# Expert layers with the inner channels on partitions: weights stationary, fetched per block into a ring of eight

## The chip, the core and the metric

The kernel runs on one core of one Trainium2 chip. A core has a matrix engine (TensorE, PE in the profile, its weight loads PEld), a vector engine (VectorE, DVE), an engine for activations and copies (ScalarE, ACT), GpSimd (POOL) and SyncE (SP), which issues most of the DMA transfers. Each engine works through its own queue in order and waits on semaphores that the others raise. The metric is the device time of one execution in microseconds, less is better.

## What is computed

One transformer block on 128 sequences of 64 tokens of width 128, all in float32. The first half is a layer norm, a cross attention with 16 heads and rotary tables, and a gated residual. The second half, in which the change lies, is a mixture of eight experts with two chosen per token:

```python
xt = layernorm(x).reshape(-1, 128)                  # 8192 tokens
logits = xt @ gate_w.T + gate_b
top_v, top_i = top_k(logits, 2)
h0 = einsum('td,ehd->eth', xt, w0) + b0[:, None, :]  # 256 inner channels per expert
h1 = einsum('td,ehd->eth', xt, w1) + b1[:, None, :]
act = h0 * silu(h1)
out_all = einsum('eth,edh->etd', act, w2) + b2[:, None, :]
out = (softmax(top_v)[:, :, None] * take(out_all, top_i)).sum(1)
x = x + tanh(g_ffn) * out
```

## The kernel before

**Stages.** The attention half goes over 64 tiles of 128 tokens, in a software pipeline that every engine follows step by step (`steps`). At its end GpSimd scatters each token's normed row, once for each of its two experts, to the HBM table `rows_by_expert`, in which every expert has its own region. VectorE then works out a list of blocks: 128 rows of one expert each, 136 blocks in all, sorted by expert. With the inputs of this case the eight experts have 11, 10, 35, 12, 28, 20, 11 and 4 blocks, 131 in all; the last 5 are padding and count as the last expert's.

**The block stage** (`block_steps`, `block_step`, lines 616 to 897) runs the experts. Step k of a lap of eight works on five blocks at once, at distances 0 to 4 (`ROWS_T`, `HIDDEN`, `GLU`, `ACT_T`, `RESULT`). For one block:

- SP loads its 128 rows from HBM into one of eight slots of `rows` (L440).
- PE transposes them (L625), ACT copies the transpose out of PSUM (L745).
- PE multiplies with the rows stationary and the 512 inner channels of w0 and w1 moving, one matmul (L642). The tokens are on the partitions of the result, so the bias is a row.
- DVE adds the bias row `b01`, 512 wide (L1158). ACT takes silu of one half (L758). DVE multiplies the halves (L1153).
- PE transposes the product in two halves (L633), ACT copies them out (L750), PE multiplies by w2 in two accumulating matmuls (L658).
- DVE adds the bias b2 (L1172), ACT multiplies by the routing weight (L762), GpSimd scatters the block to `results_by_slot` (L888).
- In between DVE copies the block's target indices and routing weights out of the slot (L1145, L1146), which frees the slot for SP.

All weights of the eight experts stay in SBUF (`w01`, `w2`); the program reads a block's expert from a number per lap, on PE and DVE (`lap_word`), and computes an offset into them. PE goes through one step as transpose, two transposes, the wide matmul, the two matmuls with w2.

**SP's queue.** SP runs ahead of the others by up to eight blocks. Its program for a lap of eight blocks (`load_blocks`) is twice: read four row numbers of `blk_row_i` from SBUF into registers (`listed`, L365), then four times wait for the slot and issue the load. `listed` is a TENSOR_LOAD and, for each number, register operations and a bounds assertion:

```python
at = listed(mybir.EngineType.SP, blk_row_i, 8 * lap + quad, 4, E * REGION)
for k in range(quad, quad + 4):
    if again:
        sp.wait_ge(weight_done, 8 * lap + k - 7)
    sp.dma_start(rows[:, k, :], rows_dram[bass.ds(at[k - quad], P), :]).then_inc(r_in[k], 16)
```

**The end.** When all blocks are scattered, SP loads the results back in 16 chunks, DVE and POOL add them to x, and SP stores x.

Of the kernel before, what the change touches and what calls it, by code (L numbers as in the profile page):

```python
# [24 lines left out]
P = 128  # L25
# [25 lines left out]
ROWS_T, META, HIDDEN, GLU, ACT_T, RESULT = 0, 1, 1, 2, 3, 4  # L51
BLOCK_DRAIN = 4
# [46 lines left out]
def block(ii, k, lag):  # L99

    return 8 * ii + (k - lag)
# [9 lines left out]
def flamingo_block(nc, a, out):  # L111
    with ExitStack() as ctx:
# [7 lines left out]
        rows_dram = nc.dram_tensor("rows_by_expert", [E * REGION + P, ROW], F32, kind="Internal").ap()  # L120
        result_dram = nc.dram_tensor("results_by_slot", [2 * TOKENS, D], F32, kind="Internal").ap()
# [32 lines left out]
        w01 = sb("w01", [P, E * 2 * H])  # L154
        b01 = sb("b01", [P, E * 2 * H])
        w2 = sb("w2_sb", [P, E * 2 * D])
# [67 lines left out]
        blk_row_i = sb("blk_row_i", [P, BLOCKS], I32)  # L224

# [3 lines left out]
        hid = sb("hid", [P, 2, 2 * H])  # L229
        silu = sb("silu", [P, 2, H])  # L230
        act_sb = sb("act_sb", [P, 2, H])
# [96 lines left out]
        h_done = sem("hidden_done")  # L328
        hb_done = sem("hidden_biased")
        silu_done = sem("silu_done")  # L330
        act_done = sem("act_done")
        at_done = sem("act_turned")
        at_ready = sem("act_t_ready")
# [11 lines left out]
        W_LOADS = 2  # L345
# [42 lines left out]
        def _(sp):  # L388
# [3 lines left out]
            def load_expert(e, part):  # L392

                if part == 0:
                    sp.dma_start(w01[:, bass.ts(e, 2 * H)], a["w01"][:, bass.ts(e, 2 * H)]).then_inc(w_in2, 16)
                elif part == 1:
                    sp.dma_start(w2[:, bass.ts(e, 2 * D)], a["w2"][:, bass.ts(e, 2 * D)]).then_inc(w_in2, 16)
                elif part == 2:
                    sp.dma_start(b01[:, bass.ts(e, 2 * H)], wide(a["b01"][bass.ts(e, 2 * H)], P)).then_inc(w_in2, 16)
                elif part == 3:  # L400
                    sp.dma_start(b2[:, bass.ts(e, D)], wide(a["b2"][bass.ts(e, D)], P)).then_inc(w_in2, 16)

# [10 lines left out]
            for part in range(4):  # L413
                load_expert(0, part)
# [14 lines left out]
            sp.wait_ge(list_ready, 2)  # L429
# [45 lines left out]
        def _(pe):  # L475
# [4 lines left out]
            pe.wait_ge(setup_done, 1)  # L480

# [133 lines left out]

            pe.wait_ge(w_in2, 64 * E)
            pe.wait_ge(list_ready, 2)

            def block_step(ii, k, expert, hidden_at):
                if block_runs(ii, k, ROWS_T):  # L620
# [4 lines left out]
                    nc.tensor.transpose(ps[:, 2 + k % 2, 0:P], rows[:, k, 0:D], ident[:]).then_inc(rt_done, 1)  # L625
                if block_runs(ii, k, ACT_T):
                    j = block(ii, k, ACT_T)
                    r = (k - ACT_T) % 2
                    pe.wait_ge(act_done, j + 1)
                    if block_runs(ii, k, ACT_T + 2):  # L630
                        pe.wait_ge(at_ready, j - 1)
# [4 lines left out]
                if block_runs(ii, k, HIDDEN):  # L636
                    j = block(ii, k, HIDDEN)
                    r = (k - HIDDEN) % 2
                    pe.wait_ge(rt_ready, j + 1)
                    if block_runs(ii, k, HIDDEN + 2):  # L640
                        pe.wait_ge(hb_done, j - 1)
# [4 lines left out]
                result_at = next_at = None  # L646
                if block_runs(ii, k, RESULT):
                    result_at = nc.snap(expert(k - RESULT) * (2 * D), engines=[mybir.EngineType.PE])
                if k < 7 and block_runs(ii, k + 1, HIDDEN):
                    next_at = nc.snap(expert(k + 1 - HIDDEN) * (2 * H), engines=[mybir.EngineType.PE])  # L650
                if block_runs(ii, k, RESULT):
                    j = block(ii, k, RESULT)
                    r = (k - RESULT) % 2
                    pe.wait_ge(at_ready, j + 1)
                    if block_runs(ii, k, RESULT + 2):
                        pe.wait_ge(yb_done, j - 1)
                    for c in range(2):
                        last = nc.tensor.matmul(ps[:, 6 + r, 0:D], act_t[:, r, c, :],  # L658
                                                w2[:, bass.ds(result_at + c * D, D)], start=(c == 0), stop=(c == 1))
                    last.then_inc(y_done, 1)  # L660

                return next_at

            def lap(ii, count, words=None, ahead=False):
                words = words or last_and_this_lap(mybir.EngineType.PE, ii)
                expert, next_words = experts_near(words), (words[1], None)
# [577 lines left out]
```

## Time and profile before

| | us |
|---|---|
| median of 3 runs | 733.1 (733.04 to 734.71) |
| span of the profiled execution | 731.8 |
| attention and routing, to the first row load of the block stage | 444.6 |
| block stage, first row load to the last scatter's start | 444.6 to 690.1 |
| adding up and storing | 690.1 to 731.8 |

Over the whole span PE is busy 622.1 us (85%), DVE 595.7 (81%), ACT 517.0 (71%), POOL 484.1 (66%). The profiler counts neither SP's register work nor its issues as busy time, so SP has no share in that list. A line of the page names the source line, the engine, the operation, the tile written and the tiles read, the count, the time busy, the mean in ns of one, and the idle time of the engine ahead of it with what ended it. Matmuls are pipelined: the time that one adds to a row of them is the distance between starts, not its own length. "SPq" marks what SP's queue did.

### The profile page before, as it was taken

The page shows a single profiled execution, that of the slowest core. Times are in us where ns is not written, and L with a number is a line of the kernel's source. Part 1 is how long each engine was busy: PE and PEld are TensorE (multiplying, and loading weights), DVE is VectorE, ACT ScalarE, POOL GpSimd, SP SyncE. Part 2 cuts the span into 40 slices and gives each one's busy share as a digit, 9 for nine tenths or more (in the row PEclk, how much of TensorE's full clock was granted, in tenths as well). Part 3 has the DMA queues.
Part 4 walks back from the last instruction along what each step waited for, and adds up shares of the span by engine and source line. Part 5 has one row for each costly group of instructions (what it writes and reads, how often), then busy time and mean ns, then how long its engine had stood idle before and what let it go on. Part 6 is the DMA issues. An engine that isn't in the chain of part 4 may idle for free.

```text
span 731.8 us, 24017 instructions
## 1 busy us (share of the span) xinstructions
PE 622.1 (85%) x6346; PEld 445.3 (61%) x6347; DVE 595.7 (81%) x1971; ACT 517.0 (71%) x1405; POOL 484.1 (66%) x770
## 2 busy tenths in 40 slices
PE   1799999999999999999999405999999999999500
PEld 0567777777777777777776303666666666666300
DVE  5579999999999999999999553887888878878442
ACT  1799999999999999999997203666666666666400
POOL 6544577788888887888887771655555555546555
PEclk9999999999999999999999656999999999999855
DMA  2311212213113122121100022222222222222199
GB/s 65 99 42 29 63 44 68 64 47 75 51 58 68 43 66 65 47 84 49 36 23 28 30 73 57 80 77 74 80 72 74 76 73 76 79 68 71 45 340 319
DMA packets 63460, 54.50 MB, mean 74 GB/s; under 512 B 9757, under 2 KB 55072, under 8 KB 63409
## 3 DMA queue, kind: packets, MB, share of 16 engines
q1 hardware_dynamic: 54960, 36.95, 18.4%
q0 software_dynamic: 8448, 16.93, 6.7%
q8 instruction: 25, 0.41, 0.2%
q14 instruction: 27, 0.21, 0.1%
HBM read 32.13 MB, written 22.23 MB: 74 GB/s over the span
## 4 chain that ended last, share of the span: by engine, by line
PE 74%; DVE 7%; issue 5%; ACT 5%; DMA 4%; POOL 3%; SPq 1%; DVEq 0%; POOLq 0%; ACTq 0%
PE ps L642 16%; PE ps L495 14%; PE ps L570 8%; PE ps L658 8%; PE ps L508 6%; PE ps L552 4%; PE ps L633 4%; DMA k_bd<-results_by_slot 3%; PE ps L541 3%; PE ps L592 3%; PE ps L625 2%; POOL rows_by_expert L814 2%; PE ps L595 2%; ACT k_bd L691 1%; PE ps L598 1%
## 5 line engine op out<-in xcount | busy, mean ns | idle before, releaser
L888 POOL DMA_INDIRECT results_by_slot<-yw,home_i x136 | 133.1, 978 | 116.4 <-issue 60.9
L814 POOL DMA_INDIRECT rows_by_expert<-routed,place_i x128 | 132.3, 1033 | 33.6 <-issue 29.1
L642 PE MATMUL ps<-w,rows_t 128*128 x272 | 144.6, 614 | 0.0
L495 PE MATMUL ps<-k_bd,q_bd 128*128 128x512 f32 x256 | 125.4, 612 | 0.8 <-DVE probs L995 0.8
L658 PEld LDWEIGHTS ps<-w_sb,act_t 128*128 128x128 f32 x544 | 81.8, 191 | 64.1 <-issue 61.5
L758 ACT ACTIVATE silu<-hid 128x256 f32<-128x256 f32 x136 | 56.7, 417 | 80.3 <-DVE hid L1158 78.8
L691 ACT ACTIVATE k_bd<-k_rot,head_mask 128x256 f32<-128x256 f32 x256 | 108.4, 496 | 0.0
L1158 DVE TENSOR_TENSOR hid<-ps,b 128x512 f32<-128x512 f32 x136 | 93.9, 691 | 7.2 <-PE ps L642 2.7
L658 PE MATMUL ps<-w_sb,act_t 128*128 x544 | 82.9, 275 | 0.0
L508 PEld LDWEIGHTS ps<-ident,probs 128*128 128x128 f32 x512 | 59.9, 141 | 33.7 <-issue 32.7
L988 DVE TENSOR_REDUCE peak<-ps 128x16 f32<-128x1024 f32 x64 | 77.8, 1216 | 3.2 <-PE ps L495 2.9
L995 DVE TENSOR_TENSOR probs<-ps,peak 128x1024 f32<-128x1024 f32 x64 | 78.4, 1224 | 0.2
L570 PE MATMUL ps<-turned,by_row 128*64 128x128 f32 x1024 | 71.0, 281 | 5.0 <-ACT turned L706 4.0
L731 ACT ACTIVATE probs<-probs 128x512 f32<-128x512 f32 x128 | 72.9, 618 | 2.4 <-DVE probs L995 2.0
L1153 DVE TENSOR_TENSOR act_sb<-hid,silu 128x256 f32<-128x256 f32 x136 | 57.9, 425 | 19.8 <-ACT silu L758 15.5
L702 ACT COPY probs_t<-ps 128x512 f32<-128x512 f32 x128 | 68.1, 583 | 6.1 <-PE ps L508 5.6
L508 PE MATMUL ps<-ident,probs 128*128 128x128 f32 x512 | 66.5, 273 | 0.4 <-ACT probs L731 0.4
L625 PE MATMUL ps<-ident,rows 128*128 128x128 f32 x136 | 38.4, 282 | 31.6 <-DMA rows<-rows_by_expert 25.8
L570 PEld LDWEIGHTS ps<-turned,by_row 128*64 128x64 f32 x1024 | 56.0, 138 | 12.0 <-issue 6.5
L495 PEld LDWEIGHTS ps<-k_bd,q_bd 128*128 128x128 f32 x256 | 43.6, 190 | 32.1 <-issue 32.1
L834 POOL TENSOR_TENSOR rstd<-var_eps,minus_half 128x2 f32<-128x2 f32 x74 | 53.6, 724 | 5.8
L967 DVE TENSOR_TENSOR rope_mul<-ps,by_row 128x512 f32<-128x512 f32 x64 | 44.2, 691 | 13.4 <-PE ps L570 10.1
(148 smaller groups left out, 1331.0 us busy)
## 6 DMA issues: line engine op xcount, KB each, us to landing
rows<-rows_by_expert SPq DMA_DIRECT2D x136, 65.0 KB, 1.8
k_bd<-results_by_slot SPq DMA_DIRECT2D x16, 512.0 KB, 5.0
x_sb<-in_x SPq DMA_DIRECT2D x64, 64.0 KB
ctx_in<-in_ctx SPq DMA_DIRECT2D x64, 64.0 KB, 1.9
out<-x_sb SPq DMA_DIRECT2D x16, 256.0 KB, 4.4
results_by_slot<-yw,home_i POOLq DMA_INDIRECT x136, 2.6
w<-in_w SPq DMA_DIRECT2D x8, 256.0 KB
b<-in_b SPq DMA_DIRECT2D x8, 256.0 KB
```

What stands on the lines that cost most here:

```text
L495: nc.tensor.matmul(score_ps[:, u, :], q_bd[:, n, h, u].rearrange("p b q -> p (b q)"), k_bd[:, n, h, u].rearrange("p h k -> p (h k)"), star ...
L508: last = nc.tensor.transpose(pt_ps[:, u, j * P:(j + 1) * P], probs[:, r, u, 2 * j:2 * j + 2, :].rearrange("p h k -> p (h k)"), ident[:])
L570: last = nc.tensor.matmul(proj_ps[64 * b:64 * b + 64, 256 * turn + 128 * u:256 * turn + 128 * u + 128], w[:, turn, 64 * u:64 * u + 64], tu ...
L642: nc.tensor.matmul(ps[:, r, :], rows_t[:, r, :], w01[:, bass.ds(hidden_at, 2 * H)], start=True, stop=True).then_inc(h_done, 1)
L658: last = nc.tensor.matmul(ps[:, 6 + r, 0:D], act_t[:, r, c, :], w2[:, bass.ds(result_at + c * D, D)], start=(c == 0), stop=(c == 1))
L691: last = nc.scalar.activation(k_bd[:, (k - lag) // 2 % 2, :, :, h, :], k_rot.rearrange("p u t k -> p t u k"), ACT.Copy, scale=head_mask[:, ...
L731: nc.scalar.activation(v, v, ACT.Exp, scale=SCALE).then_inc(exp_done, 1)
L814: nc.gpsimd.indirect_dma_start(out=rows_dram, out_offset=bass.IndirectOffsetOnAxis(ap=place_i[:, r, slot:slot + 1], axis=0), in_=routed[:, ...
L888: nc.gpsimd.indirect_dma_start(out=result_dram, out_offset=bass.IndirectOffsetOnAxis(ap=home_i[:, r, :], axis=0), in_=yw[:, r, :], in_offs ...
L988: nc.vector.tensor_reduce(peak[:, r], v, AX.X, ALU.max).then_inc(peak_done, 1)
L995: nc.vector.tensor_tensor(probs[:, r], v, peak[:, r].unsqueeze(3).to_broadcast([P, 2, 8, S]), ALU.subtract).then_inc(shifted, 1)
L1158: nc.vector.tensor_tensor(hid[:, r, :], ps[:, r, :], b01[:, bass.ds(hidden_at, 2 * H)], ALU.add).then_inc(hb_done, 1)
```

## The change

The inner channels go on the partitions. The four slices of 128 channels of w0 and w1 become the stationary operand, and the block's transposed rows move (128 columns each); the result is already the transposed one that w2 needs. So the two transposes of the product and their copy on ACT are gone. The bias is now one number per partition: ACT adds b1 in the silu, from PSUM, in two instructions of 128 columns, and DVE adds b0 and multiplies in one instruction per half, from PSUM. The bias columns are made once at the start (a transposition on PE, a copy on ACT) and DVE copies a block's four columns to `b_col` in every step. The pipeline is one step shorter (`RESULT` at distance 3).

The weights no longer stay in SBUF. In the attention half SP copies them from the inputs to an HBM table `weights_by_expert`, and in the block stage SP loads each block's 128 x 768 numbers (393 KB) into a ring `wall` of eight slots, beside the block's rows. The load has a condition: it moves nothing when the slot already holds that expert, and raises its semaphore either way. For this SP reads two more lists, `blk_wall_i` (where) and `blk_new_i` (whether). PE's and SP's reads of experts change accordingly: PE needs no offsets any more and reads no lap word.

```diff
-ROWS_T, META, HIDDEN, GLU, ACT_T, RESULT = 0, 1, 1, 2, 3, 4
-BLOCK_DRAIN = 4
+ROWS_T, META, HIDDEN, GLU, RESULT = 0, 1, 1, 2, 3
+BLOCK_DRAIN = 3
+WALL = 2 * H + 2 * D
...
-                    sp.dma_start(w01[:, bass.ts(e, 2 * H)], a["w01"][:, bass.ts(e, 2 * H)]).then_inc(w_in2, 16)
+                    sp.dma_start(wall_dram[bass.ts(e, P), 0:2 * H], a["w01"][:, bass.ts(e, 2 * H)]).then_inc(w_in2, 16)
...
+            sp.dma_start(b01_rows[:], a["b01"].rearrange("(r p) -> r p", p=P)).then_inc(w_in, 16)
...
-            sp.wait_ge(list_ready, 2)
+            sp.wait_ge(list_ready, 4)
+            sp.wait_ge(w_in2, 48 * E)
...
                     at = listed(mybir.EngineType.SP, blk_row_i, 8 * lap + quad, 4, E * REGION)
+                    of = listed(mybir.EngineType.SP, blk_wall_i, 8 * lap + quad, 4, (E - 1) * P)
+                    new = listed(mybir.EngineType.SP, blk_new_i, 8 * lap + quad, 4, 1)
                     for k in range(quad, quad + 4):
                         if again:
                             sp.wait_ge(weight_done, 8 * lap + k - 7)
                         sp.dma_start(rows[:, k, :], rows_dram[bass.ds(at[k - quad], P), :]).then_inc(r_in[k], 16)
+                        if again:
+                            sp.wait_ge(y_done, 8 * lap + k - 7)
+                        sp.dma_start(wall[:, k, :], wall_dram[bass.ds(of[k - quad], P), :],
+                                     cond=new[k - quad]).then_inc(wall_in[k], 16)
...
+            nc.tensor.transpose(ps[:, 0, 0:4 * E], b01_rows[:], ident[0:4 * E, 0:4 * E]).then_inc(b_turned, 1)
+            pe.wait_ge(b_cols_done, 1)
...
-                    for c in range(2):
-                        last = nc.tensor.transpose(ps[:, 4 + r, c * P:(c + 1) * P],
-                                                   act_sb[:, r, c * P:(c + 1) * P], ident[:])
-                    last.then_inc(at_done, 1)
...
-                    nc.tensor.matmul(ps[:, r, :], rows_t[:, r, :], w01[:, bass.ds(hidden_at, 2 * H)],
-                                     start=True, stop=True).then_inc(h_done, 1)
...
+                    pe.wait_ge(wall_in[q], 16 * (ii + (k - HIDDEN) // 8) + 16)
+                    if block_runs(ii, k, HIDDEN + 2):
+                        pe.wait_ge(act_done, j - 1)
+                    for w, done in ((1, h1_done), (0, h0_done)):
+                        for c in range(2):
+                            last = nc.tensor.matmul(ps[:, 2 * r + w, c * P:(c + 1) * P],
+                                                    wall[:, q, w * H + c * P:w * H + (c + 1) * P],
+                                                    rows_t[:, r, :], start=True, stop=True)
+                        last.then_inc(done, 1)
...
-                    nc.scalar.copy(act_t[:, r].rearrange("p c t -> p (c t)"),
-                                   ps[:, 4 + r, 0:2 * P]).then_inc(at_ready, 1)
...
-                    nc.scalar.activation(silu[:, r, :], hid[:, r, H:2 * H], ACT.Silu).then_inc(silu_done, 1)
...
+                    act.wait_ge(h1_done, j + 1)
+                    act.wait_ge(b_col_done, j + 1)
+                    if block_runs(ii, k, HIDDEN + 2):
+                        act.wait_ge(act_done, j - 1)
+                    for c in range(2):
+                        nc.scalar.activation(silu[:, r, c, :], ps[:, 2 * r + 1, c * P:(c + 1) * P], ACT.Silu,
+                                             bias=b_col[:, (k - HIDDEN) % 8, 2 + c:3 + c]).then_inc(silu_done, 1)
...
+                    nc.vector.tensor_copy(b_col[:, q, :], b01_cols[:, bass.ds(columns_at, 4)]).then_inc(b_col_done, 1)
...
+                    for c in range(2):
+                        last = nc.vector.scalar_tensor_tensor(
+                            act_t[:, r, c, :], ps[:, 2 * r, c * P:(c + 1) * P], b_col[:, (k - GLU) % 8, c:c + 1],
+                            silu[:, r, c, :], ALU.add, ALU.mult)
+                    last.then_inc(act_done, 1)
```

In the built program, SP's queue in the loop over laps reads before, from the loop's head on ("ISA" rows are register operations and assertions; L365 is `listed`):

```order
L443 ISA
L365 TENSOR_LOAD blk_row_i
L365 ISA x8
L439 REGISTER_ALU
L440 ISA [waits weight_copied]
L440 DMA rows<-rows_by_expert 128x130
```

Now, in the same place and right behind the unchanged read of `blk_row_i` (L370 is `listed`, L448 and L451 are the two loads):

```order
L370 REGISTER_ALU
L370 TENSOR_LOAD blk_wall_i
L370 ISA x8
L370 REGISTER_ALU
L370 TENSOR_LOAD blk_new_i
L370 ISA x8
L447 REGISTER_ALU
L448 ISA [waits weight_copied]
L448 DMA rows<-rows_by_expert 128x130
L451 ISA [waits y_done]
L451 DMA wall<-weights_by_expert 128x768
```

Two lists of four numbers stand ahead of each four blocks' loads that were not there, and behind every load of rows stands a load of weights with register operations of its own and a wait for the block eight back. In the loop that makes six lists and sixteen loads for eight blocks, where there were two and eight.

PE's queue, one step of the block stage, before:

```order
L625 MATMUL ps<-ident,rows 128x128 [waits rows_t_ready,rows_in1]
L633 MATMUL ps<-ident,act_sb 128x128 [waits act_t_ready,act_done]
L633 MATMUL ps<-ident,act_sb 128x128
L642 ISA [waits hidden_biased,rows_t_ready]
L642 MATMUL ps<-w,rows_t 128x512
L648 ISA
L658 ISA [waits y_biased,act_t_ready]
L658 MATMUL ps<-w_sb,act_t 128x128
```

And now:

```order
L635 MATMUL ps<-ident,rows 128x128 [waits rows_t_ready,rows_in4]
L644 MATMUL ps<-wall,act_t 128x128 [waits y_biased,act_t_ready]
L644 MATMUL ps<-wall,act_t 128x128
L652 REGISTER_ALU
L658 MATMUL ps<-rows_t,wall 128x128 [waits act_t_ready,expert_in3,rows_t_ready]
L658 MATMUL ps<-rows_t,wall 128x128 x3
```

The transposes of the product are gone, the matmuls with w2 stand ahead of the hidden layer, and the hidden layer is four matmuls of 128 columns that wait for the weights' load as well (`expert_in3`, a slot of the ring).

## Rows read from the trace of the kernel before

**Rows 1.** Windows: stretch, its us, busy of each engine (x), clock, DMA share, GB/s.

```profile
405.00:440.00 35.00, 5.64 (x37) 4.09 (x36) 18.30 (x79) 2.75 (x6) 26.22 (x34) 0.54 0.17 54
440.00:466.00 26.00, 19.29 (x82) 11.82 (x83) 13.81 (x49) 11.65 (x39) 7.08 (x8) 0.77 0.26 65
500.00:560.00 60.00, 57.60 (x307) 39.55 (x305) 48.41 (x167) 39.11 (x136) 33.81 (x35) 1.00 0.26 73
```

**Rows 2.** Timeline, one step of the block stage, PE, DVE and ACT.

```profile
577.75 0.61 PE L658 MATMUL ps<-w_sb,act_t 128*128 x4
578.05 0.69 DVE L1158 TENSOR_TENSOR hid<-ps,b 128x512 f32<-128x512 f32 x1
578.20 0.27 PE L625 MATMUL ps<-ident,rows 128*128 128x128 f32 x1
...
578.52 1.02 PE L642 MATMUL ps<-w,rows_t 128*128 x2
...
578.77 0.42 ACT L758 ACTIVATE silu<-hid 128x256 f32<-128x256 f32 x1 [0.50 <-DVE hid L1158]
...
579.23 0.42 DVE L1153 TENSOR_TENSOR act_sb<-hid,silu 128x256 f32<-128x256 f32 x1 [0.17 <-ACT silu L758]
579.38 0.61 PE L658 MATMUL ps<-w_sb,act_t 128*128 x4
...
579.68 0.69 DVE L1158 TENSOR_TENSOR hid<-ps,b 128x512 f32<-128x512 f32 x1
```

**Rows 3.** SP's waits over the whole span: us in total, times, longest.

```profile
SPq L440 <- DVE weight L1146: 91.5, 93, 2.7
```

**Rows 4.** SP's timeline at the stage's start, merged: first start, length, count of issues.

```profile
444.59 1.94 SPq L440 DMA_DIRECT2D rows<-rows_by_expert  x4
```

```profile
444.59 5.37 SPq L440 DMA_DIRECT2D rows<-rows_by_expert  x8
```

```profile
444.59 7.53 SPq L440 DMA_DIRECT2D rows<-rows_by_expert  x9
```

**Rows 5.** By source line, SP's register work and issues: ns min/median/max.

```profile
L365 SPq FUSED_REGOPS  x160: 51/147/177, 422.4 to 664.7; - x160
L365 SPq TENSOR_LOAD <-blk_row_i x34: 296/300/485, 443.1 to 663.6; - x34
L439 SPq ALU_OP  x112: 33/37/41, 451.5 to 666.8; - x112
L440 SPq DMA_DIRECT2D rows<-rows_by_expert  x136: 332/333/359, 444.6 to 670.7; - x136
```

**Rows 6.** The page, DMA issues: count, KB each, median us to landing.

```profile
rows<-rows_by_expert SPq DMA_DIRECT2D x136, 65.0 KB, 1.8
k_bd<-results_by_slot SPq DMA_DIRECT2D x16, 512.0 KB, 5.0
```

**Rows 7.** Groups by line of the block stage: busy us, mean ns, idle before.

```profile
L1153 DVE TENSOR_TENSOR act_sb<-hid,silu 128x256 f32<-128x256 f32 x136 | 57.9, 425 | 19.8 <-ACT silu L758 15.5 <-issue 2.9
L758 ACT ACTIVATE silu<-hid 128x256 f32<-128x256 f32 x136 | 56.7, 417 | 80.3 <-DVE hid L1158 78.8 <-issue 1.5
L762 ACT ACTIVATE yw<-y_sb,weight 128x128 f32<-128x128 f32 x136 | 52.7, 387 | 1.5 <-DVE y_sb L1172 1.2
L1172 DVE TENSOR_TENSOR y_sb<-ps,b_sb 128x128 f32<-128x128 f32 x136 | 38.4, 283 | 3.1 <-PE ps L658 1.4 <-issue 1.2
```

**Rows 8.** Timeline, the last two scatters of the block stage.

```profile
688.81 0.98 POOL L888 DMA_INDIRECT results_by_slot<-yw,home_i  x1 [0.30 <-issue]
690.09 0.98 POOL L888 DMA_INDIRECT results_by_slot<-yw,home_i  x1 [0.30 <-issue]
```

**Rows 9.** Timeline, the first matmuls of the hidden layer after the pause.

```profile
447.39 2.07 PE L642 MATMUL ps<-w,rows_t 128*128 x2
```

**Rows 10.** Timeline of ACT at the program's start.

```profile
14.62 0.49 ACT L724 ACTIVATE xn<-x_sb,shift,rstd 128x128 f32<-128x128 f32 x1 [9.75 <-POOL shift L838]
```

More of the change, by code:

```diff
@@ L153, in flamingo_block @@
         tgate = sb("tgate", [P, 2])
-        w01 = sb("w01", [P, E * 2 * H])
-        b01 = sb("b01", [P, E * 2 * H])
-        w2 = sb("w2_sb", [P, E * 2 * D])
+        wall = sb("wall", [P, 8, WALL])
+        b01_rows = sb("b01_rows", [4 * E, P])
+        b01_cols = sb("b01_cols", [P, 4 * E])
         b2 = sb("b2_sb", [P, E * D])
@@ L327, in flamingo_block @@
         rt_ready = sem("rows_t_ready")
-        h_done = sem("hidden_done")
-        hb_done = sem("hidden_biased")
+        wall_in = [sem(f"expert_in{i}") for i in range(8)]
+        b_turned = sem("bias_columns_turned")
+        b_cols_done = sem("bias_columns_copied")
+        b_col_done = sem("bias_columns_picked")
+        h1_done = sem("hidden1_done")
+        h0_done = sem("hidden0_done")
         silu_done = sem("silu_done")
-        act_done = sem("act_done")
-        at_done = sem("act_turned")
-        at_ready = sem("act_t_ready")
+        act_done = sem("act_t_ready")
         y_done = sem("y_done")
@@ L412, in _ @@
                 load(0, k)
-            for part in range(4):
+            for part in range(3):
                 load_expert(0, part)
@@ L613, in _, with block_step @@
             steps(pe, step)
[L616 to L619 removed]
+            def block_step(ii, k):
                 if block_runs(ii, k, ROWS_T):
@@ L624, in block_step @@
                         pe.wait_ge(rt_ready, j - 1)
[L625 to L631, printed above, removed]
-                    for c in range(2):
-                        last = nc.tensor.transpose(ps[:, 4 + r, c * P:(c + 1) * P],
-                                                   act_sb[:, r, c * P:(c + 1) * P], ident[:])
-                    last.then_inc(at_done, 1)
[L636 to L641, printed above, removed]
-                    nc.tensor.matmul(ps[:, r, :], rows_t[:, r, :], w01[:, bass.ds(hidden_at, 2 * H)],
-                                     start=True, stop=True).then_inc(h_done, 1)
[L646 to L650, printed above, removed]
+                    nc.tensor.transpose(ps[:, 4 + k % 2, 0:P], rows[:, k, 0:D], ident[:]).then_inc(rt_done, 1)
                 if block_runs(ii, k, RESULT):
@@ L658, in block_step @@
                         last = nc.tensor.matmul(ps[:, 6 + r, 0:D], act_t[:, r, c, :],
-                                                w2[:, bass.ds(result_at + c * D, D)], start=(c == 0), stop=(c == 1))
+                                                wall[:, q, 2 * H + c * D:2 * H + (c + 1) * D],
+                                                start=(c == 0), stop=(c == 1))
                     last.then_inc(y_done, 1)
-                return next_at
+                if block_runs(ii, k, HIDDEN):
+                    j = block(ii, k, HIDDEN)
+                    r = (k - HIDDEN) % 2
+                    q = (k - HIDDEN) % 8
+                    pe.wait_ge(rt_ready, j + 1)
+                    pe.wait_ge(wall_in[q], 16 * (ii + (k - HIDDEN) // 8) + 16)
[7 more added lines that the diff above has]
+                        last.then_inc(done, 1)
             def lap(ii, count, words=None, ahead=False):
-                words = words or last_and_this_lap(mybir.EngineType.PE, ii)
-                expert, next_words = experts_near(words), (words[1], None)
-                hidden_at = expert(-HIDDEN) * (2 * H) if block_runs(ii, 0, HIDDEN) else None
                 for k in range(count):
-                    hidden_at = block_step(ii, k, expert, hidden_at)
-                    if ahead and k == 4 and block_runs(ii, 8, ROWS_T):
-                        next_words = (words[1], lap_word(mybir.EngineType.PE, ii + 1))
-                return next_words
+                    block_step(ii, k)
             block_steps(pe, lap)
@@ L682, in _ @@
             act.wait_ge(setup_done, 1)
+            act.wait_ge(b_turned, 1)
+            nc.scalar.copy(b01_cols[:], ps[:, 0, 0:4 * E]).then_inc(b_cols_done, 1)
             def spread_keys(ii, k, lag, heads):
@@ L1146, in block_step @@
                     nc.vector.tensor_copy(weight[:, q, :], rows[:, q, D:D + 1]).then_inc(weight_done, 1)
+                    columns_at = nc.snap(expert(k - META) * 4, engines=[mybir.EngineType.DVE])
+                    nc.vector.tensor_copy(b_col[:, q, :], b01_cols[:, bass.ds(columns_at, 4)]).then_inc(b_col_done, 1)
                 if block_runs(ii, k, GLU):
```

71 lines of the change are left out of this document (30 added, 41 removed).

## The prediction

> **What bounds the kernel now.** I read the windows first. In the middle of the block stage PE is busy 57.6 of 60 us at the full clock [rows 1], so PE or something of the same pace sets the step. The timeline of one step shows both. On PE the four passes with w2 begin at 577.75, the transpose at 578.20, the two passes of the wide matmul at 578.52, and the next step at 579.38 [rows 2]: 0.45 + 0.32 + 0.86 = 1.63 us, back to back. A pass of 128 columns thus costs 0.11 us (0.45 / 4) and the wide matmul 0.86. Beside it DVE and ACT go round: bias 578.05, silu 578.77, product 579.23, next bias 579.68, also 1.63 us [rows 2]. The 136 blocks take from 444.59 [rows 4] to the last scatter at 690.09 [rows 8], some 1.75 us a block with the loops' ends in it.
>
> The third thing to read is what the busy shares leave out: SP. Its waits say 91.5 us, 93 times, for the slots that DVE frees [rows 3]. SP is early nearly every time, by about 1 us. That is its slack, and it is all of it: SP has no other reserve than the 0.7 to 1 us a block that it now waits.
>
> **What SP costs now.** At the stage's start SP runs without a wait. Four issues take 1.94 us in the merged row, the last one's own 0.33 off and shared by three gaps: 0.54 us an issue (address arithmetic, then 0.333 of the DMA instruction) [rows 4, 5]. Eight issues take 5.37: 5.04 between first and last start, 7 x 0.54 = 3.8 off, leaves about 1.3 us for one list of four numbers. Nine take 7.53: between the eighth and ninth start lie 7.20 - 5.04 = 2.16, one issue, one list and 0.3 us of loop entry [rows 4]. The list agrees with its parts: 0.30 for the TENSOR_LOAD and four times 0.147 for the register operations, with assertions and gaps [rows 5]; I take 1.36. Eight blocks cost SP 7.2 us, 0.9 a block, half of the 1.75 it has.
>
> **What SP costs then.** For eight blocks in the loop, by those rows:
> - six lists instead of two, 6 x 1.36 = 8.2, and 0.4 for the register rows between them and the longest TENSOR_LOADs (0.485 against 0.300 [rows 5]);
> - eight loads of rows, 0.54 and one more register operation each (0.037 and its gap) [rows 5], 8 x 0.61 = 4.9;
> - eight loads of weights. Instruction and form are those of the rows' load; the register operations are more (address times condition), so 0.54 to 0.62 each, I take 0.58: 4.6;
> - the loop's end and head, 0.3 by the entry above to 0.5: 0.4.
>
> Sum 18.5 us for eight blocks, **2.31 us a block**, against 1.75 now. SP no longer has slack; it becomes the bound, and the engines wait for it. Neither wait in its queue matters then (the slot is freed by the copy of META, the ring by the y matmuls of the block eight back): both ended long before. Size has no part in an issue's cost (0.333 for 65 KB), so a weights load costs SP as much as a rows load. When its condition is false it moves nothing; whether the instruction is then shorter no row shows. Its bounds are 0.333, as now, and 0.04, a register operation [rows 5]. By the list of blocks 56 of the 128 weight loads in the loop are true and 72 false. I take it at nearly full cost, since it is still a DMA that has to raise its semaphore; the lower end is 72 x 0.29 = 21 us less in all.
>
> The Trainium skill, page "Runtime: NRT & Kernel Launch", section "Instruction fetch mechanics", gives about 200 ns per register for a register load, also in bulk. Four would be 0.8 us where the row here has 0.300 for four from SBUF [rows 5]. By the page a list would be 1.86 and a lap 3 us longer, and the time some 855 us; the row is of the very instruction, so it decides.
>
> **The engines, now covered by SP.** PE: one transpose pass, four with w2 and eight of 128 columns for the hidden layer, 13 x 0.11 = 1.43 us against 1.63; the two transposes (0.22) are the gain, the wide matmul (0.86) and its eight short passes (0.88) come out even. DVE loses 0.69 + 0.43 and gets two products of 128 columns from PSUM, each 0.2 to 0.35 (between half of L1153 and more than L1172 [rows 7]), and a copy of 0.14. ACT loses a copy and gets two silus for one, each 0.25 to 0.4. There is a new round: silus of a block, product on DVE, then the b2 addition queued behind it on DVE, then the weighting on ACT, and behind it the next silus: 0.42 to 0.8, 0.43 to 0.7, 0.28, 0.39 [rows 7] and 0.1 of hand-overs, with overlaps 1.5 to 1.9 us. All of this is under 2.31. The scatters on POOL come at 1.28 us apart at their fastest [rows 8], also under.
>
> **The rest.** In the attention half SP issues one transfer fewer per expert; PE is not touched; 0. At the start PE's transposition and ACT's copy of the bias columns wait for the setup, which ends some 2 us before ACT's first norm at 14.62, for which it waits 9.75 us for POOL [rows 10]: under a microsecond, and hidden; 0 to 0.5. The list's two further operations on DVE end long before SP's wait for the scatters; 0.
>
> **Sum.** The first list begins at 444.59 - 1.45 = 443.1. The unrolled first lap costs SP 6 x 1.36 + 16 x 0.54 = 16.8: the loop begins at 459.9. Sixteen laps of 18.5 are 296: it ends at 755.9. The last four blocks' first issue is 0.4 + 4 x 1.19 before that, at 750.9 or so. Their rows land 1.8 us later [rows 6]; the four come faster (1.19 apart) than the engines take them, so from there it is four steps, the first ones on a PE that has rested (2.8, see below) and the others at 1.6: 8.6. Then the last block's own way: hidden 0.9, silu 0.7, product 0.6, w2 0.5, bias 0.3, weighting 0.4, 0.8 to the scatter: 4.2. Last scatter at 765.5, 75.4 later than now. From there 731.8 - 690.1 = 41.7 as before. Span 807. The profiled execution before has 731.8 and the median of the runs 733.1, 1 us over, within the runs' spread. **Forecast 807 us, 1.10 times the time before.** Its own range: the weights' issue and lists 0.5 us a lap dearer give +8, waits for real weight loads at changes of expert up to +8; false conditions half cheap give -11, the engines' tail -3. So 790 to 825.
>
> **Rivals.**
> 1. *False conditions are nearly free.* Mechanism: the sequencer drops the transfer before any descriptor work. 0.29 us x 72 off: 786, and 778 with the cheapest lap otherwise. For it: no bytes move. Against: the semaphore must rise by 16 all the same. Same sign.
> 2. *The engines bound, SP hidden: the change does what it says.* SP would have to need under 14 us a lap, against 18.5; even with free false conditions it is 17. Then PE's 0.2 us x 136 = 27 comes off, a pipeline step (1.6) too, and the three lists ahead of the first block (2 x 1.36) and the first weights (1 to 3 us by landings of 1.8 for 65 KB and 5.0 for 512 KB [rows 6]) come on: 708; if the DVE/ACT round of 1.6 binds instead, 732.
> 3. *PE at the half clock throughout, the slower side.* In the pause before the stage the granted clock is 0.54, the first wide matmul takes 2.07 us for two passes against 1.02, and the stretch to 466 has 0.77 [rows 1, 9, 2]. With SP's three lists (4.1 us) between groups of four blocks PE rests up to 3.5 us each time. If the clock then never came back, 13 passes at 0.22 are 2.85 us a block, over SP's 2.31, and PE would bind: 447 + 2 + 136 x 2.85 = 837 for the last block's matmuls, 883 in all. Against it: at that pace PE would have no rests, and on the same row it was at full clock some 5 us after the start. Half speed for part of each group fits under SP (two blocks at 2.85 and two at 1.6 are 8.9 of 9.25). The skill's page "TensorE: Matmul & The Clock Gate", section "What's actually happening", has the idle engine at 1.2 GHz and the busy one at 2.4; the windows agree (0.54 at rest, 1.00 in the stage).
> 4. *DMA traffic.* 64 true loads of 393 KB are 25 MB; at a change of expert eight of them fall in one lap of 18.5 us, 170 GB/s over today's 73 [rows 1], in reach of the 512 KB transfers' 5.0 us [rows 6]. Worth at most a wait of 1 us for each of seven changes; in the forecast's range.
>
> **How the numbers follow.** The forecast 0.76 (790 to 825), rival 1 0.16 (778 to 790), rival 3 or a dearer list 0.04 (over 828), rival 2 0.04 (0.03 at 708 to 730, 0.01 at 732). The range 778 to 828 leaves out 2 and 3. Faster by over 0.3% (about what a measurement of this kernel can tell from no change) 0.03, within 0.01, slower 0.96.
>
> **What would show it.** Right: the waits of SP for freed slots are gone, PE and DVE wait for `rows` and `wall` loads, merged rows of SP give 18 to 19 us a lap, the steps come in groups of four every 9.2 us, and PE is busy under two thirds of the stage. A false weights load shows its length directly. Rival 2 is right if SP still waits for `weight` or `y` in most blocks. The clock in the windows of the stage tells rival 3. Wrong would be the forecast's sum if the lists of a lap are read in less than 1.3 us each.

## The result, and the profile after

The changed kernel takes **797.5 us** (median of 4 runs, 797.02 to 798.74) against 733.07 before (4 runs beside it, 732.63 to 734.71): a ratio of **1.088, 95% interval 1.086 to 1.089**. The forecast was 807 with a range of 778 to 828. The profiled execution has a span of 795.6, and this is what is compared with the forecast's sum below.

The windows, same stretches and columns as [rows 1]:

```profile
440.00:466.00 26.00, 12.50 (x84) 11.34 (x84) 7.20 (x38) 8.20 (x25) 4.87 (x6) 0.70 0.49 156
500.00:560.00 60.00, 45.14 (x365) 41.44 (x365) 33.84 (x166) 30.86 (x112) 26.78 (x29) 1.00 0.33 98
560.00:620.00 60.00, 45.21 (x349) 41.18 (x349) 32.51 (x163) 30.80 (x108) 26.37 (x27) 0.97 0.52 164
```

PE was busy 57.6 of 60 us in the middle of the stage, now 45.1, with the clock still at 1.00 and 0.97. POOL scattered 35 blocks in these 60 us, now 29. No engine of the five is full, so the bound is either a round in which they wait for each other or something that this view doesn't have. PE is busy three quarters of this stretch, where the prediction's sign was under two thirds.

The waits of the block stage (us in total, times, longest), SP's own queue last:

```profile
POOL results_by_slot L882 <- ACT yw L746: 154.7, 108, 16.2
PE ps L635 <- DMA rows<-rows_by_expert: 99.0, 58, 28.4
ACT yw L746 <- DVE y_sb L1166: 86.3, 119, 1.3
```

```profile
SPq L451 <- PE ps L644: 0.6, 3, 0.2
```

SP's 91.5 us of waits for freed slots [rows 3] are gone; three waits for a ring slot with 0.6 us are what is left. In their place PE waits 99.0 us for loads of `rows`, 28.4 of it in the pause before the stage. In the kernel before, the pause was all of it:

```profile
PE ps L625 <- DMA rows<-rows_by_expert: 25.8, 1, 25.8
```

The waiting has moved from the queue that issues to the engines that are fed.

SP's own rows say what fills it. FUSED_REGOPS rows are register operations. By source line in the loop (count: ns min/median/max, first and last start), to be held against [rows 5]:

```profile
L370 SPq FUSED_REGOPS  x400: 56/147/173, 461.3 to 737.4; - x134
L370 SPq TENSOR_LOAD <-blk_row_i x32: 294/300/310, 461.0 to 733.3; - x32
L370 SPq TENSOR_LOAD <-blk_wall_i x32: 295/297/494, 462.5 to 734.8; - x32
L370 SPq TENSOR_LOAD <-blk_new_i x32: 295/298/353, 463.9 to 736.2; - x32
...
L448 SPq DMA_DIRECT2D rows<-rows_by_expert x128: 332/333/636, 465.4 to 741.4; - x128
...
L451 SPq FUSED_REGOPS  x128: 133/133/158, 465.8 to 741.8; - x128
L451 SPq MOVE wall<-weights_by_expert x128: 29/29/29, 466.0 to 742.0; - x128
L451 SPq DMA_DIRECT2D wall<-weights_by_expert x128: 84/84/598, 466.1 to 742.0; - x128
```

There are 32 lists of rows, two a lap: 31 spacings from 461.0 to 733.3 are 8.78 us each, **17.6 us a lap, 2.20 a block**, and all of it is SP's own work. The three lists of a half lap begin at 461.0, 462.5 and 463.9, so a list is 1.4 to 1.5 us. The last row was foreseen wrongly: the median load of weights takes 0.084 us, not 0.33. SP's timeline has both kinds, with three lists between the groups:

```profile
511.44 0.34 SPq L448 DMA_DIRECT2D rows<-rows_by_expert  x1
512.08 0.33 SPq L451 DMA_DIRECT2D wall<-weights_by_expert  x1
512.66 0.33 SPq L448 DMA_DIRECT2D rows<-rows_by_expert  x1
513.27 0.08 SPq L451 DMA_DIRECT2D wall<-weights_by_expert  x1
...
515.11 0.08 SPq L451 DMA_DIRECT2D wall<-weights_by_expert  x1
520.12 0.34 SPq L448 DMA_DIRECT2D rows<-rows_by_expert  x1
...
523.60 0.08 SPq L451 DMA_DIRECT2D wall<-weights_by_expert  x1
528.32 0.34 SPq L448 DMA_DIRECT2D rows<-rows_by_expert  x1
```

A pair with a true condition takes 1.22 us (511.44 to 512.66). Four false pairs and three lists take 8.2 (520.12 to 528.32). From 515.11 to 520.12 SP issues nothing: three lists, 4.4 to 4.5 us, and the loop's end. In these 5 us no block is released.

Under this bound the engines have a pace of their own. It shows where two or three blocks stand ready, here on ACT, with the hand-overs (columns as in [rows 2]):

```profile
634.09 0.40 ACT L746 ACTIVATE yw<-y_sb,weight 128x128 f32<-128x128 f32 x1 [0.72 <-issue]
...
634.40 0.60 ACT L756 ACTIVATE silu<-ps,b_col 128x128 f32<-128x128 f32 x2
...
635.04 0.61 DVE L1156 SCALAR_TENSOR_TENSOR act_t<-ps,b_col,silu 128x128 f32<-128x128 f32 x2 [0.52 <-ACT silu L756]
...
635.56 0.28 DVE L1166 TENSOR_TENSOR y_sb<-ps,b_sb 128x128 f32<-128x128 f32 x1
...
635.88 0.40 ACT L746 ACTIVATE yw<-y_sb,weight 128x128 f32<-128x128 f32 x1 [0.72 <-issue]
...
636.19 0.35 ACT L756 ACTIVATE silu<-ps,b_col 128x128 f32<-128x128 f32 x1
```

From silus to silus 634.40 to 636.19: 0.64 to the product, 0.52 to the b2 addition queued behind it, 0.32 to the weighting, 0.31 to the next silus. **1.79 us**, longer than the 1.63 of before, and hidden under SP's 2.20.

The groups that took the place of [rows 7] (busy, mean ns, idle before):

```profile
L1156 DVE SCALAR_TENSOR_TENSOR act_t<-ps,b_col,silu 128x128 f32<-128x128 f32 x272 | 82.9, 346 | 73.6 <-ACT silu L756 62.6 <-PE ps L658 4.3 <-PE ps L644 3.0
L756 ACT ACTIVATE silu<-ps,b_col 128x128 f32<-128x128 f32 x272 | 82.5, 353 | 0.6 <-PE ps L658 0.6
L746 ACT ACTIVATE yw<-y_sb,weight 128x128 f32<-128x128 f32 x136 | 54.6, 402 | 98.5 <-DVE y_sb L1166 86.3 <-issue 12.2
```

One silu of 256 columns was 417 ns, the pair of 128 is 706 by its means and 0.61 us in the timeline, where the two overlap. The product goes from 425 to 692 by the means in the same way.

The end of the stage, to be held against [rows 8]:

```profile
752.41 0.98 POOL L882 DMA_INDIRECT results_by_slot<-yw,home_i  x1 [0.86 <-ACT yw L746]
753.69 0.98 POOL L882 DMA_INDIRECT results_by_slot<-yw,home_i  x1 [0.30 <-issue]
```

### The profile page after: what moved, and what is told of

It reads as the page before. It is cut to its first block and busy times, and to the rows that moved or that the text cites. A ratio compares the mean times of both kernels' runs of the same rounds, so it can differ in the third digit from the quotient of the medians.

```text
span 795.6 us, 25748 instructions
## 1 busy us (share of the span) xinstructions
PE 616.9 (78%) x6891; PEld 496.2 (62%) x6891; DVE 565.4 (71%) x2110; ACT 513.2 (65%) x1406; POOL 483.6 (61%) x770
## 5 line engine op out<-in xcount | busy, mean ns | idle before, releaser
L658 PE MATMUL ps<-rows_t,wall 128*128 128x128 f32 x1088 | 150.1, 283 | 0.0
L658 PEld LDWEIGHTS ps<-rows_t,wall 128*128 128x128 f32 x1088 | 138.9, 200 | 0.0
L1156 DVE SCALAR_TENSOR_TENSOR act_t<-ps,b_col,silu 128x128 f32<-128x128 f32 x272 | 82.9, 346 | 73.6 <-ACT silu L756 62.6
L746 ACT ACTIVATE yw<-y_sb,weight 128x128 f32<-128x128 f32 x136 | 54.6, 402 | 98.5 <-DVE y_sb L1166 86.3
L644 PE MATMUL ps<-wall,act_t 128*128 128x128 f32 x544 | 90.2, 290 | 2.1 <-DVE act_t L1156 1.4
L635 PEld LDWEIGHTS ps<-ident,rows 128*128 128x128 f32 x136 | 19.8, 145 | 111.9 <-DMA rows<-rows_by_expert 82.0
L742 ACT COPY rows_t<-ps 128x128 f32<-128x128 f32 x136 | 35.8, 264 | 79.4 <-PE ps L635 78.9
L756 ACT ACTIVATE silu<-ps,b_col 128x128 f32<-128x128 f32 x272 | 82.5, 353 | 0.6 <-PE ps L658 0.6
L644 PEld LDWEIGHTS ps<-wall,act_t 128*128 128x128 f32 x544 | 74.1, 198 | 8.0 <-DVE act_t L1156 6.2
L1166 DVE TENSOR_TENSOR y_sb<-ps,b_sb 128x128 f32<-128x128 f32 x136 | 38.8, 285 | 38.1 <-PE ps L644 37.5
```

The lines of the kernel that those rows point to most:

```text
L658: last = nc.tensor.matmul(ps[:, 2 * r + w, c * P:(c + 1) * P], wall[:, q, w * H + c * P:w * H + (c + 1) * P], rows_t[:, r, :], start=True, ...
L756: nc.scalar.activation(silu[:, r, c, :], ps[:, 2 * r + 1, c * P:(c + 1) * P], ACT.Silu, bias=b_col[:, (k - HIDDEN) % 8, 2 + c:3 + c]).then ...
L1156: last = nc.vector.scalar_tensor_tensor(act_t[:, r, c, :], ps[:, 2 * r, c * P:(c + 1) * P], b_col[:, (k - GLU) % 8, c:c + 1], silu[:, r, c ...
```

## The experiments

The theory: SP's instructions set the pace (2.2 us a block), and under them lies the new round of ACT and DVE (1.79), and under that PE. The rivals: that the engines' new instructions or the bytes of the weights cost the time.

### Take SP's part away, or do it alone

**The ring filled once.** In the loop there is neither a list of weights nor a load of them:

```diff
-                    of = listed(mybir.EngineType.SP, blk_wall_i, 8 * lap + quad, 4, (E - 1) * P)
-                    new = listed(mybir.EngineType.SP, blk_new_i, 8 * lap + quad, 4, 1)
+                    if not again:
+                        of = listed(...)
+                        new = listed(...)
...
-                        if again:
-                            sp.wait_ge(y_done, 8 * lap + k - 7)
-                        sp.dma_start(wall[:, k, :], ...
+                        if not again:
+                            sp.dma_start(wall[:, k, :], ...
...
-                    pe.wait_ge(wall_in[q], 16 * (ii + (k - HIDDEN) // 8) + 16)
+                    pe.wait_ge(wall_in[q], 16)
```

> The changed kernel with SP's part of the change only in the unrolled first lap: in the loop no list of weight addresses, no list of conditions and no load of weights. It leaves out the fetching of the right expert's weights after the first lap, so the matmuls use the first lap's weights all along; every engine still runs the same instructions. Theory (SP's issue time is the bound, and under it lies the new round of ACT and DVE, which the trace of the changed kernel shows at 1.79 us a step where rows stand ready): SP falls back to some 7.5 us a lap, and the time to 446 + 138 x 1.79 + some 5 for the loop's ends + 42 = 740, so 736 to 750. Rival A (the engines' bound is PE with 13 passes, some 1.45 us a step): 700 to 715. Rival B (SP is not what binds; the engines themselves need 2.2 us a block): 790 to 800.

Measured: 754.2 us (753.17 to 755.21), ratio 1.029 (1.027 to 1.031). 43 us are gone, and SP waits for the slots again, as in [rows 3]:

```profile
SPq L449 <- DVE weight L1145: 104.0, 93, 2.8
```

ACT now has the pace of 1.79 throughout:

```profile
519.91 0.40 ACT L746 ACTIVATE yw<-y_sb,weight 128x128 f32<-128x128 f32 x1 [0.72 <-issue]
...
521.74 0.40 ACT L746 ACTIVATE yw<-y_sb,weight 128x128 f32<-128x128 f32 x1 [0.76 <-DVE y_sb L1166]
...
523.53 0.40 ACT L746 ACTIVATE yw<-y_sb,weight 128x128 f32<-128x128 f32 x1 [0.72 <-DVE y_sb L1166]
```

Both rivals, 700 to 715 and 790 to 800, fall. The time is 4 us over the theory's 736 to 750: the ends of the loops cost more than the 5 us put in for them, since once in 16 blocks the spacing is 2.79 instead of 1.79 (eight times 1.0).

**SP's part alone**, in the kernel before, which has no use for the ring (it lies over attention buffers that are free by then):

```diff
                     at = listed(mybir.EngineType.SP, blk_row_i, 8 * lap + quad, 4, E * REGION)
+                    of = listed(mybir.EngineType.SP, blk_wall_i, 8 * lap + quad, 4, (E - 1) * P)
+                    new = listed(mybir.EngineType.SP, blk_new_i, 8 * lap + quad, 4, 1)
...
+                        if again:
+                            sp.wait_ge(y_done, 8 * lap + k - 7)
+                        sp.dma_start(wall[:, k, :], wall_dram[bass.ds(of[k - quad], P), 0:2 * H],
+                                     cond=new[k - quad]).then_inc(wall_in[k], 16)
```

> The kernel before, with SP's part of the change alone: the table of weights in DRAM, the two further lists and the conditional load of each block into a ring of eight that nobody reads (262 KB a load, since no more room is free). Theory: SP takes 17 to 18.5 us a lap here too and binds, 785 to 800. Rival B (the engines' new instructions cost the time): 733 to 738. If half of it were SP's and half the engines': 760 to 770.

Measured: 800.3 us (799.39 to 801.1), ratio 1.092 (1.090 to 1.094), at the very top of the 785 to 800 expected. The engines run their old program, and the whole loss is there. SP's half laps come as in the changed kernel, 8.75 us apart (31 spacings):

```profile
L372 SPq TENSOR_LOAD <-blk_row_i x32: 296/298/351, 460.9 to 732.3; - x32
```

So what was added to SP's queue makes the whole loss by itself; the engines' new instructions, which cost 21 us in the run before this one, add nothing under it. This run moves weights too (262 KB a load); whether SP's instructions or the bytes cost the time is for the runs below to tell.

**The two further lists alone**, without any load of weights:

> The kernel before with the two further lists on SP and no loads of weights. Theory (cost by instruction): 7.2 us a lap plus four lists at 1.36 and 0.4 make 13.0, just under the engines' pace of 13.97 us a lap, so most is hidden: 733 to 742. If SP waited for a list's values much longer than its instructions last, it would be over 745. Rival B: 733.

Measured: 737.7 us (735.68 to 739.64), ratio 1.006 (1.004 to 1.008). Half laps are 6.85 us apart, hardly less than the 6.9 at which the engines paced them in the kernel before (450.2 to 663.6, 31 spacings), but SP now waits only 3.5 us in all where it waited 91.5 [rows 3]:

```profile
L368 SPq TENSOR_LOAD <-blk_row_i x32: 296/299/405, 455.8 to 668.0; - x32
```

```profile
SPq L445 <- DVE weight L1155: 3.5, 4, 1.1
```

The four lists a lap used up nearly all the slack. They cost 4.5 us, of which 2.5 stand ahead of the first weighting (458.2 against 455.7). The loads of weights then went 63 us over the edge. The lists don't do the harm by themselves. The loads without the lists were not run; by an estimate from the rows, 7.2 us a lap and eight loads of 0.58, 11.8, they would stay under the engines' 14 too.

### The price of a load that moves nothing

**Every condition true**: all 136 loads fetch 393 KB, 53 MB in the stage.

```diff
-            nc.vector.tensor_tensor(blk_new_i[:, 8:], blk_em[:, 8:], blk_em[:, 0:BLOCKS - 8],
-                                    ALU.not_equal).then_inc(list_ready, 1)
+            nc.vector.tensor_tensor(blk_new_i[:, 8:], blk_em[:, 8:], blk_em[:, 8:],
+                                    ALU.is_equal).then_inc(list_ready, 1)
```

> The changed kernel with the condition true for every block, so all 136 loads of weights move 393 KB. Theory (a load with a false condition takes SP 0.08 us, one with a true condition 0.33, and bytes cost nothing here): 72 x 0.25 = 18 us more, 812 to 819. If a true load's bytes bound the time (53 MB in 300 us, 178 GB/s, beside the rows): over 822. If the condition made no difference to the lap: 796 to 800.

Measured: 815.9 us (815.68 to 816.32), ratio 1.113 (1.111 to 1.115), 18.4 over the changed kernel where 72 x 0.25 = 18 were expected. The loads have one length now, and the bytes arrive 3.5 us after their issue:

```profile
L451 SPq DMA_DIRECT2D wall<-weights_by_expert x128: 337/337/928, 465.2 to 760.5; - x128
...
DMA to landing us min/median/max: 3.2/3.5/4.0
```

393 KB cost SP 0.337 us and 65 KB 0.333: 128 rows each. A false load costs 0.084. The Trainium skill, page "Perfetto Trace Analysis", section "DMA Instruction — HWDGE (DVE, Sync)", says that the profiled time of such an instruction runs until its descriptors are made and its semaphore is pushed, without the movement of data; 0.337 and 0.333 us for 393 and 65 KB agree with it.

### The assertions, and the order on ACT

**SP's block lists without bounds assertions**, in the changed kernel:

```diff
-                table[0:1, bass.ds(first, count)], engines=(engine,), min_val=0, max_val=most)[1])
+                table[0:1, bass.ds(first, count)], engines=(engine,), min_val=0, max_val=most,
+                skip_runtime_bounds_check_because=why)[1])
...
-                    new = listed(mybir.EngineType.SP, blk_new_i, 8 * lap + quad, 4, 1)
+                    new = listed(mybir.EngineType.SP, blk_new_i, 8 * lap + quad, 4, 1, "the block list is built in range")
```

The same word stands behind `at` and `of`; DVE's lists keep their assertions.

> The changed kernel with the bounds assertions taken off SP's block lists (the values are in range by the way the list is built); same loads, same waits, same transfers. Theory (SP's instructions are the bound): each list falls from 1.4 us to some 0.4, six of them give 6 us a lap, SP comes to about 11.6 us a lap and is hidden; the round of 1.79 us on ACT and DVE takes over as in the run with the ring filled once (754.2): 752 to 760, the upper part if the first use of a new expert's weights waits for its transfer. Rival (the six loads of list values from SBUF themselves, or the DMA instructions, hold SP, not the assertions): 780 to 797.

Measured: 749.5 us (748.75 to 749.98), ratio 1.022 (1.020 to 1.024): **48 us less for the same lists, loads and bytes**. So neither the bytes nor the loads of list values held SP, but the assertions with their register operations. Of a list only the load is left, 0.3 us and a gap of 0.1:

```profile
L370 SPq TENSOR_LOAD <-blk_new_i x31: 296/298/328, 461.1 to 682.2; - x31
L370 SPq TENSOR_LOAD <-blk_row_i x30: 294/302/384, 466.7 to 681.4; - x30
L370 SPq TENSOR_LOAD <-blk_wall_i x30: 295/297/361, 467.1 to 681.8; - x30
```

SP is early again, and waits for the ring:

```profile
SPq L452 <- PE ps L645: 51.9, 66, 1.9
```

It is 4.8 us better than the ring filled once, and under the 752 to 760 that was expected from it. The ring filled once still has the assertions in its first lap, and its first weighting starts 3.7 us later (457.05 against 453.35). Both have the pace of 1.79 us a block, so fetching the weights costs nothing that the pace shows once SP has the time to issue it.

**And the silus first on ACT**, on top of the unchecked lists. This opens the round:

```diff
-                if block_runs(ii, k, RESULT):
-                    j = block(ii, k, RESULT)
-                    act.wait_ge(yb_done, j + 1)
-                    nc.scalar.activation(yw[:, (k - RESULT) % 8, :], ...
                 if block_runs(ii, k, HIDDEN):
...
                         nc.scalar.activation(silu[:, r, c, :], ...
...
+                if block_runs(ii, k, RESULT):
+                    j = block(ii, k, RESULT)
+                    act.wait_ge(yb_done, j + 1)
+                    nc.scalar.activation(yw[:, (k - RESULT) % 8, :], ...
```

> As the run with unchecked lists, and on ACT the silus of a block ahead of the weighting of the block two steps older (they stood behind it). Theory: the round silus, product, b2 addition, weighting, silus is then open, and the step is set by PE's 13 passes, 1.5 to 1.6 us against 1.79: 136 x 0.19 to 0.29 = 26 to 39 us under the run without the swap, 715 to 730, less than before. Rival (the round is not what sets the step of 1.79, PE or the hand-overs to it are): no change against that run, 752 to 760.

Measured: **707.2 us** (706.14 to 708.92), ratio 0.965 (0.963 to 0.967), 42 us less for an exchange of two places, and less than before the change. The 715 to 730 expected was too careful. Windows, first of the run without the exchange, then with it:

```profile
500.00:560.00 60.00, 55.28 (x423) 47.72 (x422) 39.78 (x193) 34.68 (x131) 31.51 (x33) 1.00 0.42 122
```

```profile
500.00:560.00 60.00, 58.14 (x516) 57.39 (x515) 44.34 (x239) 42.45 (x158) 38.10 (x39) 1.00 0.59 179
```

33 scatters in 60 us became 39, and PE and its weight loads are nearly full (58.1 and 57.4 of 60 us). On ACT the weightings are 1.45 us apart, under the 1.5 to 1.6 that was expected:

```profile
563.57 0.40 ACT L757 ACTIVATE yw<-y_sb,weight 128x128 f32<-128x128 f32 x1
565.02 0.40 ACT L757 ACTIVATE yw<-y_sb,weight 128x128 f32<-128x128 f32 x1
...
569.37 0.40 ACT L757 ACTIVATE yw<-y_sb,weight 128x128 f32<-128x128 f32 x1
570.82 0.40 ACT L757 ACTIVATE yw<-y_sb,weight 128x128 f32<-128x128 f32 x1
573.29 0.40 ACT L757 ACTIVATE yw<-y_sb,weight 128x128 f32<-128x128 f32 x1 [0.20 <-DVE y_sb L1167]
```

**The same exchange with the lists left as they were:**

> The changed kernel with only the order on ACT exchanged (silus ahead of the weighting), lists as they were. Theory: SP binds, and engines that are faster under it give nothing but the last few steps: 794 to 798. Rival (engines and SP share the loss, because each group of four blocks that SP releases is worked off at the engines' pace before the next comes): 770 to 790.

Measured: 796.5 us (796.2 to 796.84), ratio 1.086 (1.084 to 1.088), 1.0 under the changed kernel. What is worth 42 us when SP is out of the way is worth 1 us under it.

**The control for the lists**, the kernel before with SP's list unchecked:

> The kernel before with the bounds assertions taken off SP's block list. Theory: SP was hidden there with about 1 us a block to spare, so only the first list, ahead of the first block, gives something, 1 us or less: 731 to 734. Rival (SP's lists already cost the kernel before time): 715 to 728.

Measured: 732.6 us (732.09 to 733.44), ratio 0.9986 (0.9977 to 0.9996). SP's assertions cost 48 us where SP is the bound and 1 us where it has slack.

**No list checked on any engine**, DVE's too, beside the silus first. The step of 2.47 us instead of 1.45 above, once in 16 blocks (570.82 to 573.29), is where DVE enters its loop. One of the two reads on DVE:

```diff
-            return listed(engine, lap_experts_i, ii, 2, E ** 8 - 1)
+            return listed(engine, lap_experts_i, ii, 2, E ** 8 - 1, "eight digits under E")
```

> As the run with unchecked lists and the silus first, and DVE's reads of the laps' experts (one or two numbers a lap) without bounds assertions too. In that run's trace ACT's weightings are 1.45 us apart but 2.45 to 2.64 once in 16 blocks, where DVE starts a turn of its loop behind register operations and assertions, and 24.5 us a pair of laps stand against 16 x 1.45 = 23.2. Theory (the assertions now cost on DVE what they cost on SP): 0.6 to 1.2 us for each of 8 pairs, 697 to 702 against 707.2. Rival (loop entry itself or the register loads): 705 to 708.

> The control for it: the kernel before with no list checked on any engine (SP's block list and the laps' experts on PE and DVE). Its weightings are 1.63 us apart, with 2.97, 1.85 and 1.98 once in 16 blocks: 27.95 us a pair of laps against 26.1. Theory: 0.8 to 1.6 us for each of 8 pairs, 719 to 727 against 733. Rival (loop entry or the register loads): 730 to 733.

Measured: **702.1 us** (701.44 to 703.41), ratio 0.958 (0.956 to 0.959), 5 us less than with DVE's assertions. The kernel before with no list checked on SP, PE and DVE has 724.7 (724.1 to 725.11), ratio 0.988 (0.987 to 0.990). Both lie in what was expected, the first at its edge. In the former's trace the same place reads

```profile
569.24 0.40 ACT L757 ACTIVATE yw<-y_sb,weight 128x128 f32<-128x128 f32 x1
571.12 0.40 ACT L757 ACTIVATE yw<-y_sb,weight 128x128 f32<-128x128 f32 x1 [0.19 <-DVE y_sb L1167]
```

1.88 us where it was 2.47. Against each other, without assertions on either side, the change with the exchange on ACT is worth 724.7 - 702.1 = 22.6 us, 3.1% of the time. This is the fair price of the idea: assertions aside, it is right, if SP can issue it and ACT does it in the other order. In the order as given it loses, with SP's lists unchecked on both sides: 749.5 against 732.6.

## Why the prediction was right, and where not

The forecast of 807 was 9.5 us too high against the median, 11.4 against the span. By its own steps:

| step | forecast | trace | difference |
|---|---|---|---|
| SP's first list | 443.1 | 443.2 | +0.1 |
| the unrolled first lap | 16.8 | 17.8 | +1.0 |
| 16 laps of the loop | 296 | 281.1 | -14.9 |
| loop's end to the last scatter | 9.6 | 11.6 | +2.0 |
| last scatter to the end | 41.7 | 41.9 | +0.2 |

The loop is taken from 461.0 to 742.1, the end of the last weights load; the last scatter starts at 753.7.

- **SP becomes the bound: right**, and shown from both sides. Its part alone in the kernel before gives 800; the changed kernel without it gives 754.
- **Six lists at 1.36: right in size**, 1.4 to 1.5 measured. Their cause was named only in passing. The assertions with their register operations make about 1.05 of the 1.4; without them the lap is hidden.
- **The step that failed: a load with a false condition "at nearly full cost".** It was taken near the upper bound, 0.333, on the ground that it still raises a semaphore. It takes 0.084, near the lower bound of 0.04. Times 72 that is 18 us too much. This is the mechanism of rival 1, which had been given a chance of 0.16.
- **A load of rows and one of weights together: right.** The weights' register operations are one FUSED_REGOPS of 0.133 where the load of rows has one of 0.042, and a pair with a true condition takes 1.17 to 1.22 us for the 1.19 taken. What was a little short is the lap as a whole: with every condition true its lists of rows start 9.41 us apart (460.1 to 751.8, 31 spacings), 18.8 us a lap for the 18.5 of the sum. The prediction's sign of 18 to 19 us a lap holds there; with the false conditions it is 17.6.
- **That the total came nearer than the term is in part luck.** The loop gave back 3 of the 18 us, and the unrolled lap, the end and the last part another 3. With these 6 us the 797.5 lies in the 790 to 825 written down for the forecast and not in the 778 to 790 of rival 1, whose mechanism is the true one. SP as the bound is right in both.
- **The engines, covered: right, with one sign missed.** PE was put at 13 x 0.11 = 1.43 us a step, and with the other bounds taken away it does 1.45. The new round was put at 1.5 to 1.9 and is 1.79. One item of it was low: the copy of the bias column, taken at 0.14 us, has a mean of 0.255; it is not on the round. PE was to be busy under two thirds of the stage and is at 75%: 45.1 us for 27 blocks are 1.65 us a block, since a busy time counts each matmul's own length and not the distance between starts.
- **Rival 2 (engines bound, SP hidden): refused** by the profile. Its two prices, 708 and 732, were worked out without this round's real length. With SP hidden the kernel as it stands is at 749.5, so even there it would have lost. The 708 is nearly met once the round is opened too (707.2), but in a kernel that the rival didn't describe.
- **Rival 3 (the half clock throughout): refused.** The granted clock is 0.54 in the pause, 0.70 from 440 to 466, and 1.00 and 0.97 in the middle. At the start of the stage it cost what was foreseen: transposes of 0.47 to 0.48 us at 449.25, 451.25 and 453.57, then SP's pace again.
- **Rival 4 (traffic): nothing of it in the time.** 25 MB more in the stage are 64 true loads, and the run with all of them true is explained to 0.4 us by instructions alone.
- **The Trainium skill's register-load figure:** by the Trainium skill, page "Runtime: NRT & Kernel Launch", section "Instruction fetch mechanics", the estimate was 1.86 us a list and a time of 855. The trace has medians of 0.297 to 0.300 us for four numbers from SBUF in all three tables, so here the row decides.

What stays open: why a step at a loop's end on DVE still costs 0.4 us over the pace without any assertion (it was not separated from the register load of 0.53 to 0.62 us there), and the two other slow steps per 16 blocks.

## What to carry to other kernels

Count the issuing engine's instructions as one counts a compute engine's: its busy time is in no share of the page, and its slack is the sum of its waits. Before a change adds to that queue, add up register loads, assertions and DMA instructions per step and compare with the step; 0.9 us of 1.75 looked like plenty and was used up by two tables and one load. And when a bound is lifted, look for the next one by following one buffer round the queues: an order on ACT that closes a round with DVE cost nearly as much (42 us) as the assertions (48 us), and it showed as 1 us while the assertions were there.

## What was not expected of the hardware

- A DMA instruction whose condition is false costs its queue 0.084 us, a quarter of the 0.333 of a true one, and still raises its semaphore.
- A bounds assertion on a register value costs SP 0.147 us of register operations and about 0.26 with gaps (1.05 us for four), not far from the price of a DMA instruction (0.333) and three and a half times its share of the load that fetched it (0.30 for four numbers). On DVE the same operations take 0.201, and come to 5 us over 8 loop turns here, 8 us on PE and DVE of the kernel before.
- Two silus of 128 columns out of PSUM with a bias per partition take 0.61 us together where one of 256 from SBUF took 0.417; so a block costs ACT 0.2 us more, and DVE's product as much (0.61 against 0.425). No run tells the halves from the bias column and PSUM, which came with them.
